# Attention in a four-layer network: the values' stationary blocks of two pairs loaded 64 columns wide

## The diff under test

For the pairs 5 and 6 (of 0 to 7) the inner loop makes one step of 64 columns (TOK) in place of two of 32. The matmuls of these pairs fall from 32 to 16 each, so from 64 to 32 records of each kind. Operands, results and semaphores stay as they are.

```diff
             pe.wait_ge(s["t_copied"], 2 * j + w + 1)
             sums = sums_of(j, w)[:, w].rearrange("p g e -> p (g e)")
+            strip = TOK if LAST - 2 <= j < LAST else TOK // 2
             for g in range(4):
                 for b in range(2):
-                    for at in (TOK * b, TOK * b + TOK // 2):
-                        part = slice(at, at + TOK // 2)
+                    for at in range(TOK * b, TOK * (b + 1), strip):
+                        part = slice(at, at + strip)
                         last = nc.tensor.matmul(sums[part, 2 * (HD + 1) * g:2 * (HD + 1) * (g + 1)], PT[j % 2][w][:, g, part],
                                                 Vm[r][:, first + w, 2 * g + b, :, :].rearrange("p i e -> p (i e)"), start=True, stop=True)
             last.then_inc(s["pv_done"], 1)
```

## What the kernel has to compute

```
def _L0_conv_ref(x, qkv_w, proj_w, proj_b, bias_table):
    ...
    attn = jnp.einsum('wnqd,wnkd->wnqk', q, k) * SCALE
    attn = attn + bias[None]
    ...
    attn = jax.nn.softmax(attn, axis=-1).reshape(B * nW, NH, N, N)
    out = jnp.einsum('wnqk,wnkd->wnqd', attn, v)
    ...
    out = jnp.einsum('bchw,oc->bohw', out, proj_w) + proj_b[None, :, None, None]
...
x = x + _L0_conv_ref(_gn(x), L0_conv_qkv_w, L0_conv_proj_w, L0_conv_proj_b, L0_conv_bias_table)
x = x + _L1_conv_ref(_gn(x), ...)
x = x + _L2_conv_ref(_gn(x), ...)
x = x + _L3_conv_ref(_gn(x), ...)
```

## The kernel as it stood

| what | before |
|---|---|
| median of 3 runs | 139.53 us (138.69 to 157.66) |
| profiled execution, its time | 138.06 us |
| its span on the slowest core | 136.3 us (cores 134.1 to 136.3) |
| granted TensorE clock, mean | 0.990 |
| busy: TensorE, VectorE, ScalarE, GpSimd | 91%, 71%, 55%, 30% |
| last values matmuls of attention (L730) start | 41.6 us |

### One profiled run, no edit

The page is one execution under the profiler, slowest core; times in us unless marked ns, Lnnn a source line. Parts: engine busy times, 40 slices in busy tenths (PEclk is TensorE's granted clock), DMA queues, the critical chain, the costliest instruction groups (busy, mean ns, idle before and its releaser), DMA issues.

```text
span 136.3 us, 6145 instructions; the slowest of 8 cores (134.1 to 136.3 us)
## 1 busy us (share of the span) xinstructions
PE 123.7 (91%) x2733; PEld 85.7 (63%) x2733; DVE 97.0 (71%) x224; ACT 74.7 (55%) x162; POOL 40.5 (30%) x51
## 2 busy tenths in 40 slices
PE   5998999899879997999999999999999999999910
PEld 5984567667656982733468665666697677677300
DVE  6467999989626799397597756994946582747963
ACT  4067888977946368423245175758036604499121
POOL 7647898766645000193000000000000000652000
PEclk9999999999999999999999999999999999999996
DMA  4999800000000000000000000000000210315002
GB/s 125 198 265 167 276 8 5 0 5 7 7 5 0 5 0 5 0 5 0 0 5 0 0 5 5 5 7 5 5 0 1 52 34 5 33 13 44 2 0 77
DMA packets 3786, 4.70 MB, mean 34 GB/s; under 512 B 1520, under 2 KB 2736, under 8 KB 3760
## 3 DMA queue, kind: packets, MB, share of 16 engines
q1 hardware_dynamic: 3760, 4.31, 14.5%
HBM read 3.52 MB, written 0.26 MB: 28 GB/s over the span
## 4 chain that ended last, share of the span: by engine, by line
PE 78%; DVE 9%; ACT 8%; issue 3%; DVEq 0%; ACTq 0%
PE pair L1614 14%; PE pair L180 12%; PE pair L1021 11%; PE pair L711 5%; PE pair L701 5%; PE pair L1249 4%; PE pair L1227 4%; PE pair L730 3%; PE pair L1218 2%; ACT X L597 2%; PE pair L669 2%; PE pair L1630 2%; PE pair L1280 2%; PE pair L1056 2%; ACT PT L620 2%
## 5 line engine op out<-in xcount | busy, mean ns | idle before, releaser
L1385 POOL TENSOR_TENSOR straight<-column,part_cols 128x512 f32<-128x512 f32 x2 | 2.6, 1287 | 55.4 <-DVE column L1448 54.0
L423 POOL TENSOR_TENSOR X<-X,mx 128x1024 f32<-128x1024 f32 (+1 forms) x10 | 15.8, 1577 | 5.4 <-DVE mx L500 5.3
L1021 PE MATMUL pair<-xs,w1s 96*32 96x256 f32 (+1 forms) x216 | 15.9, 451 | 0.4 <-ACT xs L982 0.4
L1177 ACT ACTIVATE z<-pair,bias 128x138 f32<-128x138 f32 x32 | 9.5, 379 | 6.4 <-PE pair L1227 6.3
L1021 PEld LDWEIGHTS pair<-xs,w1s 96*32 96x32 f32 x216 | 6.8, 110 | 9.5 <-issue 5.4
L180 PE MATMUL pair<-ident 128*128 128x128 f32 x98 | 12.7, 281 | 0.0
L180 PEld LDWEIGHTS pair<-ident 128*128 128x128 f32 x98 | 11.5, 192 | 1.0 <-issue 0.8
L1614 PE MATMUL pair<-held_yd,w 32*32 32x512 f32 x128 | 11.6, 601 | 0.0
L496 DVE TENSOR_TENSOR X<-pair,table 128x1024 f32<-128x1024 f32 (+1 forms) x10 | 10.0, 1004 | 1.2 <-PE pair L701 1.1
L620 ACT ACTIVATE PT<-pair 128x512 f32<-128x512 f32 x16 | 8.8, 597 | 3.8 <-PE pair L711 3.7
L1614 PE MATMUL pair<-held_xyd,w 32*32 32x512 f32 x160 | 10.6, 602 | 0.0
(11 more groups left out here) (194 smaller groups left out, 284.1 us busy)
## 6 DMA issues: line engine op xcount, KB each, us to landing
w3p<-in_w3p SPq DMA_DIRECT2D x1, 544.0 KB, 6.7
w3m<-in_w3m SPq DMA_DIRECT2D x1, 544.0 KB, 6.9
xw<-in_xw SPq DMA_DIRECT2D x2, 256.0 KB, 3.1
x<-in_x SPq DMA_DIRECT2D x1, 512.0 KB, 6.0
masks<-in_masks SPq DMA_DIRECT2D x1, 384.0 KB, 5.3
own<-x SPq DMA_DIRECT2D x8, 32.0 KB, 2.0
own_mask<-head_sig SPq DMA_DIRECT2D x8, 32.0 KB, 3.1
out<-y SPq DMA_DIRECT2D x2, 128.0 KB, 1.8
```

The source lines that it names most:

```text
L423: nc.gpsimd.tensor_tensor(groups(X[j % DEEP], w), groups(X[j % DEEP], w), spread_out(mx[j % DEEP], w), ALU.subtract)\
L1021: last = nc.tensor.matmul(acc[half][g][C * b:C * b + C, columns], wts[:, 3 * g + row, :], xs[:, b, rows.start + row:rows.stop + row, :].re ...
L1177: nc.scalar.activation(dst, src, ACT.Prelu, bias=bias, alpha=SLOPE).then_inc(s["z_ready"], 1)
```

## On the chip

Change in run time: -0.47%.

| | before | after |
|---|---|---|
| median of 16 runs | 138.97 us | 138.05 us |
| ratio, 95% interval | | 0.9953 [0.993, 0.9975] |
| profiled execution, its time | 138.06 us | 138.13 us |
| TensorE records of each kind | 2733 | 2669 |

The change is a gain of 0.5%, about 0.65 us (0.0047 x 138.97), clear of the noise and just over half of the 1.1 us forecast. The two profiled executions are equally long (138.06 and 138.13 us), so their spans say nothing of the gain; their stages show where it arises and where some of it goes.

A forecast was written before the change was run, and what follows sets the result against it. The prediction took TensorE to bound the stretch, standing still twice for code: -0.98 - 0.26 + 0 = -1.24 us, less perhaps 0.2 taken back, so 139.5 - 1.1 = 138.4 us, range 137.3 to 139.5.

The forecast's parts named there:

- two pieces of "issue": TensorE standstills in the last but one pair's values (0.98 us) and output projection (0.26), read as code waits, forecast to go.
- the loads at no cost: Values of the two changed pairs: little expected from the arithmetic of halving their matmuls; the sum has + 0.
- The sum: TensorE's chain through attention: -0.98 - 0.26 + 0 = -1.24 us, with what follows shifting along.
- the place of the packet: First packet boundary moves from 38.75 us into the last pair's values, its packet landed by 39.72; the second moves behind the projection.
- 0.2 us for waits later on: Behind the chain through attention: other waits take back perhaps 0.2 us of the 1.24 us gain.

## Looking back

### Why the prediction was right or wrong

**The main cause.** The change takes code out of a stretch in which TensorE used it up faster than it was fetched. From the first norm's aggregation to the next layer's first operation the kernel before took 38.93 to 40.19 us by core, 39.60 in the mean. With the same instructions as after the change but loads of 32 columns (half of two pairs' results left out) it took 38.59 us in the mean and 38.51 to 38.74 by core. So waits for code cost 39.60 - 38.59 = 1.01 us in the mean. After the change the stage takes 39.37 us in the mean and 39.35 to 39.45 by core: the waits are gone and 39.37 - 38.59 = 0.78 us of slower loads has come in. In the mean of the cores that is a gain of only 0.23 us, but the slowest core of the stage falls from 40.19 to 39.45 us, by 0.74. The metric is the slowest core of the whole kernel, and the measured gain is 0.65 us (0.5%), between the two. How the one becomes the other is not shown: the stage is only part of the time, and in the two profiled executions the part behind it grew from 88.4 to 88.9 us in the mean and from 88.66 to 89.48 us on the slowest core, so that both took the same time (138.06 and 138.13 us).

**Right: what bounds the stretch and where the gain comes from.** I read two pieces of "issue" (0.98 and 0.26 us) as waits for the next packet of code and forecast that they would go. They went, on all cores. That it is the number of instructions, and not faster work, is shown by the kernel with loads of 32 columns: half the number of loads took as long (0.59 to 0.76 us against 0.64), and the standstills were gone. One of the two pairs made 64 wide, half of the instructions saved, removed all of the standstills in attention too (stage 39.02 us). With 64-wide strips in two earlier pairs, where as many instructions are saved outside the dense stretch, standstills of up to 0.48 us stayed there and no gain was measured (ratio 1.0004 [0.9962, 1.0046]); this is the weaker evidence, as its interval overlaps that of the change. The packets moved 16 KB each, one per some 128 loads and 128 matmuls, and the longest single standstill was 1.24 us (core 0).

**Wrong: the loads at no cost.** The sum has 0 for the loads of the two pairs; no run shows this term. The runs showed 1.01 us for 32 loads of 64 columns, 31 ns each with 18 moving columns, as L1056's with 64. Each pair's values went from 0.67 to 1.04 us on the chain, so 2 x 0.37 = 0.74 us stands in place of the 0; it is the largest miss of the sum. For 32 loads of a pair the runs have 1.01 us with 64 columns and 0.59 to 0.76 with 32. The columns alone do not set the spacing, though: loads of 32 columns came every 18 to 24 ns with strips beginning at two places, and every 10 to 11 ns with four (64 in 0.64 us, 32 in 0.35).

**Too narrow: the place of the packet.** I argued that the packet's start moves past both pairs and meets a moment when it has landed. With 32-wide strips and all code moved by half a packet, so that its start did move, the kernel was no faster (138.55 us, ratio 1.0015) and the standstills reappeared in the projection and in the last pair, 39.67 us for the stage. With 64-wide strips there were none at either place. Before the change about 128 records were used up within 3.4 to 3.8 us, standstills included, from one packet to the next on the slowest core; after it, 5.7 us passed. The spacing alone is no limit: with one pair 64 wide the packets lay 3.9 and 3.6 us apart on core 2 (at 36.1, 40.0 and 43.6 us) without a standstill.

**Mis-sized: the standstills, read off one core.** I took the 0.98 + 0.26 = 1.24 us of the profiled slowest core for all. By core the stage waited from about 0.3 to 1.6 us (38.93 and 40.19 against 38.59). One of the two cores that show only 0.14 us of "issue" there waited 0.33, as its 64 records took 1.00 instead of 0.67 us.

**The sum again.** On the slowest core of the stage: -1.6 us of waits, +0.78 us of loads, so -0.8, where the prediction had -1.24 + 0. Its 138.4 us came close to the 138.05 measured partly by luck: it started from 139.5 us, the median of the first three runs, 0.5 above the 138.97 of all 16, and its gain of 1.1 us was 0.45 too large, two errors that nearly cancel.

**What takes back the rest, partly open.** I allowed 0.2 us for waits later on. After the change the filter layer stands for 0.39 to 0.93 us near 94 us on five of eight cores, before on none there (but for 0.18 to 0.50 us at 81 to 89 us on four); it goes with where packets lie: the kernels with 64 records less or more ahead of it stood there on 5 to 7 of 8 cores, those with the old place on 0 to 1. Putting 64 records back behind attention removed these but in one execution showed others of 0.18 to 0.70 us at 82 or 88 to 89 us on all eight, and the time was 138.64 us, with the filler's own cost in it. How much of the attention's gain these waits take back is not settled: with one pair 64 wide six cores stood there too, the stage was 0.35 us shorter than after the change, and yet its ratio (0.9975 [0.9945, 1.0005]) cannot be told from that of the change (0.9953 [0.993, 0.9975]).

### What to carry to other kernels

Where TensorE runs many tiny matmuls, count records per packet of code: here the stretch that stood used about 128 in 3.8 us, from the end of one standstill to the end of the next, and the wait shows as "issue" and differs from core to core. Take just as many instructions out of that stretch as end the wait, since a wider stationary strip has a price (0.37 us for a pair here), and the second one bought nothing in attention. Moving code by padding only moved the waits. Read such a wait on all cores, since the slowest sets the time.

### What the runs showed of the hardware

- In the pairs' values 64-wide loads came every 31 ns with 18 moving columns, as those of L1056 did with 64. 32-wide ones came every 10 to 11 ns where the strips begin at four places in turn (64 in 0.64 us, 32 in 0.35) and every 18 to 24 ns where they begin at two (32 in 0.59 to 0.76 us). So 32 loads at two places took about as long as 64 at four, and 32 loads 64 columns wide took 0.25 to 0.42 us more. Why is not shown.
- The standstill in the last but one pair's values varied from 0.14 us of visible "issue" to 1.24 us between cores of one execution, while work without waits agreed to 0.1 us (39.35 to 39.45 us for the stage after the change). Why the wait differs is not shown.
